# Last MLP of a two-block layer: the fronts of its first groups in the last attention batches, three banks for the first weight, the last group in halves

**Trace summary.** One profiled execution on the slowest core, in us unless ns is written; L12 is line 12 of the kernel. 1 busy time (PEld: TensorE's weight loads), 2 busy tenths in 40 slices (PEclk: granted clock), 3 DMA queues, 4 the chain that ended last, 5 costly groups with the idle time before them and its releaser, 6 DMA issues.

```text
span 316.4 us, 8071 instructions
## 1 busy us (share of the span) xinstructions
PE 279.0 (88%) x2892; PEld 154.6 (49%) x2892; DVE 244.8 (77%) x609; ACT 183.5 (58%) x291; POOL 180.9 (57%) x348
## 2 busy tenths in 40 slices
PE   2779999999999778899989999989788999999993
PEld 2344444454444444556556565656453445555441
DVE  5479999899799985688979898899955676676432
ACT  3345777777777726777767878776545222333330
POOL 7232776897897657858676786952425444322300
PEclk9999999999999957999999999999969999999999
DMA  7950000340240001526363544430000011011112
GB/s 243 323 105 1 3 1 3 91 116 2 71 118 23 1 5 34 135 66 167 86 158 81 147 108 124 120 102 9 6 2 2 0 34 33 3 33 33 33 33 66
DMA packets 26214, 21.54 MB, mean 68 GB/s; under 512 B 4384, under 2 KB 25536, under 8 KB 25920
## 3 DMA queue, kind: packets, MB, share of 16 engines
q1 hardware_dynamic: 25600, 20.11, 23.8%
q10 hardware_dynamic: 576, 0.94, 1.0%
HBM read 4.26 MB, written 2.10 MB: 20 GB/s over the span
## 4 chain that ended last, share of the span: by engine, by line
PE 47%; DVE 19%; POOL 15%; issue 11%; SPq 3%; ACT 2%; DMA 2%; DVEq 0%; POOLq 0%
PE psum L274 40%; DVE mx L890 4%; DVE hid L836 4%; POOL q_rest L1017 3%; POOL q_part L1019 2%; POOL q_part L1023 2%; SPq L299 2%; DMA q_st<-m_T 2%; POOL k_rest L1027 1%; PE psum L470 1%; POOL xn_tile L1078 1%; PE psum L462 1%; DVE projT L911 1%; PE psum L625 1%; PE psum L537 1%
## 5 line engine op out<-in xcount | busy, mean ns | idle before, releaser
L890 DVE TENSOR_REDUCE mx<-psum 128x8 f32<-128x1024 f32 x64 | 77.0, 1211 | 14.9 <-PE psum L274 14.3
L721 ACT ACTIVATE probs<-psum 128x1024 f32<-128x1024 f32 x64 | 65.2, 1024 | 10.7 <-PE psum L274 6.1
L274 PE MATMUL psum<-w_early,h0T 128*128 128x512 f32 x128 | 68.5, 621 | 0.0
L754 ACT ACTIVATE g_act<-psum,w_late 128x512 f32<-128x512 f32 x32 | 22.0, 687 | 45.7 <-PE psum L274 45.7
L274 PE MATMUL psum<-probs,v_pad 128*32 128x128 f32 x1024 | 42.7, 286 | 0.1
L274 PE MATMUL psum<-h2T,w_late 128*128 128x512 f32 x64 | 31.3, 605 | 0.0
L274 PEld LDWEIGHTS psum<-probs,v_pad 128*32 128x32 f32 x1024 | 24.9, 112 | 8.4 <-ACT probs L721 1.6
L274 PE MATMUL psum<-g_act,w_late 128*128 128x512 f32 x64 | 28.8, 593 | 0.0
L704 ACT ACTIVATE hrnd<-hid,qscale 128x512 f32<-128x512 f32 x32 | 23.0, 720 | 9.5 <-DVE qscale L862 8.9
L274 PE MATMUL psum<-q_st,k_st 64*128 64x128 bf16 x512 | 26.1, 223 | 1.6 <-DMA q_st<-m_T 1.4
L836 DVE SCALAR_TENSOR_TENSOR hid<-psum,rstd,gate 128x512 f32<-128x512 f32 x32 | 23.8, 742 | 4.7 <-PE psum L274 2.5
(11 more groups left out here) (125 smaller groups left out, 540.5 us busy)
## 6 DMA issues: line engine op xcount, KB each, us to landing
q_st<-q_part SPq DMA_DIRECT2D x48, 128.0 KB
k_st<-k_part SPq DMA_DIRECT2D x48, 128.0 KB, 2.4
x_tok<-x SPq DMA_DIRECT2D x8, 256.0 KB, 8.3
out<-out_t SPq DMA_DIRECT2D x8, 256.0 KB, 2.2
w_late<-late SPq DMA_DIRECT2D x1, 1159.5 KB, 9.0
w_early<-early ACTq DMA_DIRECT2D x3, 256.0 KB, 5.4
k_st<-k_st SPq DMA_DIRECT2D x4, 128.0 KB, 5.5
q_st<-q_st SPq DMA_DIRECT2D x4, 128.0 KB
```

What stands on the lines that cost most here:

```text
L274: return nc.tensor.matmul(o, w, m, start=start, stop=stop, skip_group_check=shares)
L721: nc.scalar.activation(probs[:, n % 3, :, :, :].rearrange("p f j q -> p (f j q)"), psum[:, pair[0]:pair[1] + 1, :].rearrange("p a b -> p ( ...
L754: nc.scalar.activation(g_act[:, f, :], bank(2 + f % 2), ACT.Gelu_apprx_tanh, bias=wl("b_f1")[:, f:f + 1]).then_inc(c_gelu[f], 1)
L890: v.tensor_reduce(mx[:, c % 2, :, r, :], psum[:, pair[0]:pair[1] + 1, :].rearrange("p f (j k) -> p f j k", j=4), X_AXIS, ALU.max, negate=T ...
```

**Starting point.**

| what | value |
|---|---|
| median of 3 runs | 321.5 us (319.74 to 324.02) |
| profiled execution: its own time, span | 318.75 us, 316.4 us |
| PE busy | 279.0 us, 88% of the span |
| DVE busy | 244.8 us, 77% |
| ACT busy | 183.5 us, 58% |
| POOL busy | 180.9 us, 57% |
| chain that ended last, by engine | PE 47%, DVE 19%, POOL 15%, issue 11% |

**Task.**

```python
# x: 32 x 128 x 128, f32; H = 128, NH = 16, DH = 8
cond = silu(t + c_embd) @ W_c.T + b_c
g1, b1, g2, b2, a1, a2 = split(cond, 6, axis=-1)
res1 = x
h = layernorm(x) * g1[:, None, :] + b1[:, None, :]
q, k, v = heads(h @ W_qkv.T + b_qkv)
attn = softmax(q @ k^T / sqrt(DH))
o = (attn @ v).reshape(B, P, H) @ W_o.T + b_o
x = res1 + o * a1[:, None, :]                 # "proj", "res"
res2 = x
h = layernorm(x) * g2[:, None, :] + b2[:, None, :]     # "norm"
h = gelu_tanh(h @ W_f1.T + b_f1) @ W_f2.T + b_f2       # "up", "down"
x = res2 + h * a2[:, None, :]
```

**Change tried.**

1. Projection of group 0 moves from batch 27 to 25, its residual from 28 to 27, and its layer norm on GpSimd from batch 29 to 28. The modulated rows of group 0 still come at batch 30.
2. The exponentials of the last three batches use bank pairs 5-6 and 1-2 alone, so that banks 3 and 4 are free when the last maxima are taken. Projection 1 (batch 29) and residual 1 (batch 30) go there and no longer through bank 7.
3. Projection 2 is made in batch 31 through bank 7, and the residual sum of group 2 stands in batch 32.
4. The first product with the first weight for group 0 stands at the end of batch 31 and the second behind batch 32. These products go round banks 3, 4 and 0, where they had banks 2 and 3.
5. In the loop of the MLP the projection of a group stands at the end of an iteration, for the group three ahead.
6. VectorE's turning of the last attention outputs is reordered: the sums of the last pairs are inverted at batches 30 and 32, and the last turn back stands behind the statistics of group 2.
7. The last group's down product, gate, transposes, sum and store are done in two halves of two batches.

```diff
@@ -81,8 +81,9 @@
 
 
 
-FRONT = {27: ("proj", 0), 28: ("res", 0), 29: ("proj", 1), 30: ("norm", 0)}
-FRONT_END = {30: ("res", 1)}
+FRONT = {25: ("proj", 0), 27: ("res", 0), 30: ("norm", 0), 31: ("proj", 2)}
+LAST_MAX = B - LEAD
+F1_BANKS = [3, 4, 0]
 
 
 def numbered():
@@ -105,8 +106,6 @@
             shared.append(("m", b + LEAD - 1))
         if pre:
             pairs.append(("max", b + LEAD, 1))
-        if b in FRONT_END:
-            shared.append(FRONT_END[b])
 
     for s in range(A_STEPS):
         if 0 <= s - LN_LAG < B:
@@ -118,7 +117,8 @@
     for b in range(A_STEPS - B_AT, B):
         attention(b)
     for n, fill in enumerate(pairs):
-        owner.append(n % 2 if n < 2 * LEAD else n % 3)
+        late = fill[0] == "exp" and fill[1] >= LAST_MAX
+        owner.append((2, 0)[fill[2]] if late else n % 2 if n < 2 * LEAD else n % 3)
     return shared, pairs, owner
 
 
@@ -357,10 +357,14 @@
                     if stage == 3:
                         third_k(g)
 
-            for g in range(NG):
+            for g in range(NG - 1):
                 sp.wait_ge(c_out, g + 1)
                 sp.dma_start(out_d[:, g * GRP:(g + 1) * GRP, :], out_t[:, :, :]).then_inc(stored, 16)
-            sp.wait_ge(stored, 16 * NG)
+            for h in range(2):
+                a, z = h * GRP // 2, (h + 1) * GRP // 2
+                sp.wait_ge(c_out, NG + h)
+                sp.dma_start(out_d[:, B - GRP + a:B - GRP + z, :], out_t[:, a:z, :]).then_inc(stored, 16)
+            sp.wait_ge(stored, 16 * (NG + 1))
 
         @block.tensor
         def _(pe):
@@ -479,6 +483,18 @@
                 else:
                     normalized_features(g, MISC_BANK)
 
+            def up(g, f):
+                k = FC * g + f
+                if f == 0:
+                    pe.wait_ge(c_h2T, g + 1)
+                if k >= 3:
+                    pe.wait_ge(c_gelu[(k - 3) % FC], (k - 3) // FC + 1)
+                elif k == 2:
+                    pe.wait_ge(b_turn, B // 2)
+                elif k == 1:
+                    pe.wait_ge(c_x2, 2)
+                mm(bank(F1_BANKS[k % 3]), wl("f1")[:, f * P:(f + 1) * P], h2T[:, :]).then_inc(c_f1_mm[f], 1)
+
             def attention(b):
                 on, pre = 0 <= b < B, 0 <= b + LEAD < B
                 if on:
@@ -495,12 +511,17 @@
                     front(*FRONT[b])
                 if pre:
                     max_scores(b + LEAD, 1)
+                if b == LAST_MAX:
+                    pe.wait_ge(b_max, 2 * B)
+                    output_projection(1, F1_BANKS[0])
                 if on:
                     weigh(b, 0)
                 if 0 <= b + LEAD - 1 < B:
                     transpose_max(b + LEAD - 1)
-                if b in FRONT_END:
-                    front(*FRONT_END[b])
+                if b == LAST_MAX + 1:
+                    residual(1, F1_BANKS[1])
+                if b == B - 1:
+                    up(0, 0)
 
             def transpose_x(b):
                 if b % GRP == 0:
@@ -589,52 +610,53 @@
                     attention(s - B_AT)
             for b in range(A_STEPS - B_AT, B + 1):
                 attention(b)
-
-            taken_out(SHARED_FILLS[-1])
+            up(0, 1)
             pe.wait_ge(b_exp, 2 * B)
-            pe.wait_ge(b_max, 2 * B)
-
-            def mlp(i):
-                def up(f):
-                    g = i - 2
-                    if 0 <= g < NG:
-                        if f == 0:
-                            pe.wait_ge(c_h2T, g + 1)
-                        if f >= 2:
-                            pe.wait_ge(c_gelu[f - 2], g + 1)
-                        elif g:
-                            pe.wait_ge(c_gelu[f + 2], g)
-                        mm(bank(2 + f % 2), wl("f1")[:, f * P:(f + 1) * P], h2T[:, :]).then_inc(c_f1_mm[f], 1)
-
-                if i < NG:
-                    output_projection(i, 7)
-                up(0)
-                up(1)
-                up(2)
-                if i < NG:
-                    residual(i, 1)
-                up(3)
-                if i - 1 < NG:
-                    normalized_features(i - 1, 4)
-                if 0 <= i - 3 < NG:
-                    g = i - 3
-                    pe.wait_ge(c_yT, g + 1)
-                    if g:
-                        pe.wait_ge(c_out, g)
-                    for s in range(GRP):
-                        last = nc.tensor.transpose(bank(6)[:, s * P:(s + 1) * P], yT[:, s, :], eye)
-                    last.then_inc(c_y_mm, 1)
-                if 0 <= i - 2 < NG:
-                    g = i - 2
-                    if g:
-                        pe.wait_ge(c_yT, g)
-                    for f in range(FC):
-                        pe.wait_ge(c_gelu[f], g + 1)
-                        last = mm(bank(5), wl("f2")[:, f * D:(f + 1) * D], g_act[:, f, :], f == 0, f == FC - 1)
-                    last.then_inc(c_f2_mm, 1)
-
-            for i in range(2, NG + 3):
-                mlp(i)
+
+            def turn_back_y(g, n, batches):
+                for s in batches:
+                    last = nc.tensor.transpose(bank(n)[:, s * P:(s + 1) * P], yT[:, s, :], eye)
+                last.then_inc(c_y_mm, 1)
+
+            def down(g, n, batches):
+                t = slice(batches[0] * P, (batches[-1] + 1) * P)
+                for f in range(FC):
+                    pe.wait_ge(c_gelu[f], g + 1)
+                    last = mm(bank(n)[:, t], wl("f2")[:, f * D:(f + 1) * D], g_act[:, f, t], f == 0, f == FC - 1)
+                last.then_inc(c_f2_mm, 1)
+
+            def mlp(g):
+                if g:
+                    up(g, 0)
+                    up(g, 1)
+                    up(g, 2)
+                if g + 2 < NG:
+                    residual(g + 2, 1)
+                if g == 0:
+                    up(g, 2)
+                up(g, 3)
+                if g + 1 < NG:
+                    normalized_features(g + 1, 2)
+                if g:
+                    pe.wait_ge(c_yT, g)
+                    if g >= 2:
+                        pe.wait_ge(c_out, g - 1)
+                    turn_back_y(g - 1, 6, range(GRP))
+                if g < NG - 1:
+                    down(g, 5, range(GRP))
+                else:
+                    down(g, 5, range(0, GRP // 2))
+                    down(g, 2, range(GRP // 2, GRP))
+                if g + 3 < NG:
+                    output_projection(g + 3, 7)
+
+            for g in range(NG):
+                mlp(g)
+            pe.wait_ge(c_yT, NG)
+            pe.wait_ge(c_out, NG - 1)
+            turn_back_y(NG - 1, 6, range(0, GRP // 2))
+            pe.wait_ge(c_yT, NG + 1)
+            turn_back_y(NG - 1, 1, range(GRP // 2, GRP))
 
         @block.scalar
         def _(act):
@@ -751,7 +773,7 @@
                     act.wait_ge(c_f1_mm[f], g + 1)
                     if f == 0 and g:
                         act.wait_ge(c_f2_mm, g)
-                    nc.scalar.activation(g_act[:, f, :], bank(2 + f % 2), ACT.Gelu_apprx_tanh,
+                    nc.scalar.activation(g_act[:, f, :], bank(F1_BANKS[(FC * g + f) % 3]), ACT.Gelu_apprx_tanh,
                                          bias=wl("b_f1")[:, f:f + 1]).then_inc(c_gelu[f], 1)
 
         @block.vector
@@ -905,10 +927,10 @@
                 dve.wait_ge(b_prod, k + 1)
                 v.transpose(tile_cols(feat, 2 * k, 2), o_norm[:, :, :, :].rearrange("p g e d -> p (g e d)")).then_inc(b_norm, 1)
 
-            def gate_projection(g):
+            def gate_projection(g, n=MISC_BANK):
                 dve.wait_ge(c_proj_mm, g + 1)
                 for s in range(GRP):
-                    last = v.tensor_scalar(projT[:, s, :], bank(7)[:, s * P:(s + 1) * P], b_ov[:, :],
+                    last = v.tensor_scalar(projT[:, s, :], bank(n)[:, s * P:(s + 1) * P], b_ov[:, :],
                                            mods[:, 4, GRP * g + s:GRP * g + s + 1], ALU.add, ALU.mult)
                 last.then_inc(c_proj, 1)
 
@@ -942,8 +964,8 @@
             def attention(b):
                 if b >= 2 and b % 2 == 0:
                     turn_pair(b // 2 - 1)
-                if b >= 3 and b % 2 or b == B:
-                    invert_sums((b - 2) // 2)
+                if 3 <= b < B - 2 and b % 2 or b in (B - 2, B):
+                    invert_sums(b // 2 - 1)
                 if 0 <= b + LEAD < B:
                     maxima(b + LEAD, 0)
                 g = (b + 8) // GRP
@@ -951,22 +973,27 @@
                     cast_q(g)
                 if b >= 0 and b % GRP == 1 and g < NG:
                     cast_k(g)
+                if b == 25:
+                    gate_projection(0)
                 if b == 27:
-                    gate_projection(0)
-                if b == 28:
                     add_residual(0, MISC_BANK)
                 if 0 <= b + LEAD < B:
                     maxima(b + LEAD, 1)
-                if b >= 3 and b % 2 or b == B:
+                if b == 29:
+                    gate_projection(1, F1_BANKS[0])
+                if 3 <= b < B - 2 and b % 2:
```

(80 more changed lines are left out.)

**Outcome.** New time over old: 0.968, so faster.

| | before | changed |
|---|---|---|
| median | 322.37 us (319.74 to 324.02, 4 runs) | 311.69 us (311.31 to 312.72, 4 runs) |
| profiled execution, span | 318.75 us, 316.4 us | 311.83 us, 310.0 us |
| PE, DVE, ACT, POOL busy | 279.0, 244.8, 183.5, 180.9 us | 276.8, 244.5, 183.4, 180.4 us |

The ratio is 0.968, 95% interval 0.961 to 0.976: faster by 3.2%. With the runs that came beside the experiments the kernel before has 24 times, median 320.0 us; against that median the changed kernel's is 2.6% lower. A ratio with an interval comes from the fast runs alone, so it can differ from the quotient of two medians.

What follows compares the result with a forecast made beforehand. TensorE was taken to have no gap from about 244 us, so gains come from attention's end and the tail: 6.8 - 0.5 + 1.2 = 7.5 us, 321.5 - 7.5 = 314.0 us, range 310 to 318.5 us.

Steps and rivals of the forecast that it cites:

- 6.3 us net at the end of attention: End of attention: 1.9 + 0.9 us of waits, 1.5 us smaller waits and 2.5 us of clock gained, 0.5 us taken back.
- The wait behind the shared bank: End of attention: last transpose of maxima waits 1.92 us behind projection 1 in the shared bank; bank 3 removes it.
- The wait for the gate of projection 2: End of attention: 0.93 us wait, as VectorE reached this gate only after the last turn back; the change removes it.
- The 1.5 us of smaller waits: End of attention: other, smaller waits in the same stretch, estimated at about 1.5 us, counted as gained.
- The 2.5 us of the clock: End of attention: of 3.4 us of slow TensorE clock, about 2.5 us come back as the wait ahead goes.
- The third bank only takes away waits that were already hidden: Loop of the last MLP: a group still costs 9.23 us with the third bank, so nothing is gained.
- The tail's 1.2 us: After the last down product: halves leave only half of gates, transposes and sum behind it, about 1.2 us less.
- GpSimd's layer norm of group 0 ahead of the last split of maxima: End of attention: this norm in front of GpSimd's last split takes perhaps 0.5 us back.
- The way to slower: Around the transition: group fronts delay the last exponentials, TensorE idles, clock falls for 20 us, near 328 us; chance 0.04.

**Why the prediction was right on the total and wrong in several of its terms.**

The forecast was 314.0 us, 310 to 318.5, from a sum of 7.5 us: 6.3 us net at the end of attention, nothing in the loop of the last MLP, 1.2 us in the tail. Measured were 311.69 us against 322.37 (ratio 0.968, 0.961 to 0.976). In the pair of traces the span fell by 6.4 us: 4.0 at the end of attention, 1.3 in the loop, 0.0 in the tail, and 1.1 ahead of anything the change touches. So the total came out near the forecast because one term was too large and another too small, and because unchanged code happened to be 1.1 us quicker: part of that is luck.

**The main cause: at the end of attention TensorE stopped waiting on VectorE in two places.** From a copy of maxima just ahead of the change to the first product with the second weight it took 35.57 us before and 31.55 us after. Three experiments split this, each by traces with equal low clock. The kernel before with only the last turn back of attention outputs moved behind the statistics of group 2 took 33.51 us there, against 35.43 us in a trace of the kernel before with only a third bank for the first weight: 1.9 us for the move. With projection and residual of group 1 put back through the shared bank 7, the changed kernel took 1.9 us longer than its variants that have the change whole there (27.26 against 25.33 to 25.37 us, from the first copy of maxima behind projection 0 on). With projection 2 and the first up products put back behind attention it took 0.2 us longer (27.07 against 26.86 us). The three give 4.0 us, about the 3.9 us between 35.43 and 31.55 us.

**The wait behind the shared bank was named and sized rightly.** It was read as 1.9 us in one piece; undone it costs 1.9 us, mostly as two waits of 0.98 and 0.84 us.

**The wait for the gate of projection 2 was undersized.** It was read as 0.9 us from the one trace. In the kernel before with the third bank it was 1.97 us, and removing it gave 1.9. The forecast saw that VectorE reached the gate only after the last turn back, but not that this turn back waited for GpSimd, 2.40 us in that trace: GpSimd did the layer norm of group 1 first. The trace that the forecast had holds 6.8 us of low clock and this one 3.4 us, so TensorE came later to the wait there and less of it showed. Moving projection 2 and two up products into the last batches, which the forecast named beside it, was worth 0.2 us. The step that would have found this is to follow the chain of waits past VectorE's gate to GpSimd.

**The 1.5 us of smaller waits, an estimate, were not found as such.** No run shows them: what the gate gave beyond its 0.9 us is 1.0 us, and the three experiments leave nothing to assign to others.

**The 2.5 us of the clock were the failed step of the larger size.** The forecast took 10 x (1 - 0.66) = 3.4 us from the granted clock and expected most of it back once the wait ahead of the fall went. The clock fell again in the changed kernel, for 3.4 us instead of 6.8. And in the old code more low clock cost nothing that can be seen: 35.57 us with 6.8 us of it and 35.43 us with 3.4, the gate's wait being 0.93 us in the first and 1.97 us in the second. In the changed kernel, where those waits are gone, it does cost: 26.86 us with the fall and 25.33 to 25.37 us in four traces without, so 1.5 us for 3.4 us at half speed. The Trainium skill, in TensorE: Matmul & The Clock Gate, "What's actually happening", has the gate follow how busy TensorE has been recently. Here a wait of 1.13 to 1.14 us stands ahead of the fall in two traces and ahead of no fall in four, so that one hole did not decide it.

**"The third bank only takes away waits that were already hidden" was wrong.** An iteration went from 9.23 to 9.04 us. Alone in the old kernel the third bank gives 61.56 to 60.25 us over the loop, and with two banks the changed kernel is back at 61.55. TensorE looked busy without a gap because its matmul ends are modelled; the weight load of the third up product showed 0.75 us of idle time for a GELU, where its neighbours show 0.24 us of issue.

**The tail's 1.2 us did not come, because the forecast counted the engines and left out the store.** On the engines they are there: where no half waits, the last sum ends 5.34 us after the start of the last down product, against 6.52 us with the last group in one piece. In the changed kernel the first half sum waited 0.66 us for the store of the group ahead, out of the same output buffer, which landed after 4.1 us, and the last sum ended after 5.81 us. The rest went behind it: with two half stores out of the shared buffer it is 3.0 to 3.3 us from the last sum to the end of the span, with one whole store 2.55 us. So whole or in halves the tail takes 9.07 us. Where the store of the group ahead landed in 2.2 us, the halves saved 0.6 us. With a buffer of its own for the last group, the first half's sum came 0.74 us sooner and the tail took 7.56 us, in one trace. A half store of 128 KB that nothing stands ahead of landed after 1.8 us, a whole one of 256 KB after 2.2 us, and the half store issued 0.6 us behind another after 2.6 us. The Trainium skill, DMA: Bandwidth & Descriptors, "Anatomy of one DMA", gives a constant part of about 2.0 us for DMAs issued by GpSimd; by it halving a store saves little, and these stores, issued by SyncE, agree in that: 1.8 against 2.2 us.

**GpSimd's layer norm of group 0 ahead of the last split of maxima cost nothing that can be seen.** 0.5 us had been taken off for it. The transpose that needs the split ran without a wait behind TensorE's own work.

**The way to slower did not come.** The forecast had named late exponentials and a low clock for 20 us around the transition. One wait of 1.14 us for the exponentials of batch 28 is new, and the low clock became shorter, 3.4 us for 6.8.

**What the forecast could not hold.** Nearly all of the 1.1 us of the pair is a wait for a small transfer in unchanged code. And the times differ more than the traces: 10.7 us between the medians, 6.4 between the spans. Two kernels that have the change whole up to the tail had medians of 313.72 and 313.74 us against 319.9 for the kernel before beside them, so 6.2 us, with ratios of 0.984 and 0.989. The 3.2% of the four runs of the changed kernel are therefore likely too much; some 2% is an estimate from these and from the spans (6.4 of 316.4 us). In six of ten traces the clock was low between 20 and 30 us of the span, where all kernels are the same, and the work behind came up to 5 us later. That the four runs of the changed kernel missed this more often than those of before is likely from their times, but not shown, since only one run of each was traced.

**What to carry to other kernels.**

A wait on one engine is worth what stands behind it: follow it through each engine's program order before you price it, since one instruction waiting for a third engine can hold a gate that TensorE needs. Read weight loads as well as matmuls before you call TensorE's stretch free of gaps, and give a product that is drained by another engine a third bank if they are to spare. Cutting the last piece in halves paid here only where no half waited for a buffer that a store still read, and out of a shared buffer the second store took back half of what the engines had gained (0.6 of 1.2 us).

**What was not expected of the hardware.**

- TensorE's clock is low in some executions of the same code and not in others: between 20 and 30 us of the span the mean granted clock was 1.00 in four traces and 0.52 to 0.68 in six, and work that nothing had changed ended at 209.1 to 211.2 us in the four and at 212.5 to 214.4 us in the six.
- The 256 KB store of a group landed after 2.2 us as a median, and the last one ahead of the final group after 4.1 us in the changed kernel, 4.0 us in the one with two banks and 4.3 us in the one with a buffer of its own. Of two 128 KB stores issued 0.5 to 0.6 us apart the first landed after 1.8 us and the second after 2.6 us or more in the five traces that share the buffer, and after 1.8 us in the one that does not.
- Half of TensorE's speed for 3.4 us more made 0.1 us of difference (35.57 against 35.43 us) where TensorE then waited for a gate anyway, and 3.4 us of it cost 1.5 us where that wait was gone.
